# The first layer of a two-layer network as one interleaved program instead of six blocks

## What was changed

The six blocks of the first layer become one block, `first`, after the pattern of `second`. Batch 0 is prepared ahead of the heads. The feed-forward, norm, latents and keys of batch b (b = 1..3) run as side items in the 15 head steps before its first head; the second feed-forward, the last norm, logits, routing and scatter of batch b run in the steps after its last head; batch 3's fall behind the last head. The layer norm's application moves from DVE to GpSimd. The loops of the old `tiles` are unrolled.

In a head, the two large query tiles (3 and 2) keep their low halves on DVE. Tile 3's high half stays on GpSimd, tile 2's goes to ScalarE. For tiles 0 and 1 GpSimd normalises p in place, ScalarE makes the high half, GpSimd subtracts for the low half. DVE's reciprocal of head n moves to the end of step n. The output matmuls follow 4 steps behind instead of 6, with 2 transposed buffers instead of 3.

The blank fills of DRAM (4 of 1.4 MB for rows, 20 of up to 512 KB for sums) of layer one now go out between the transposes of the first 24 head pairs. In `second` they go out at heads 16 to 39 instead of 0 to 23, and the scatter waits for the 4 row fills only.

```diff
+def first(nc, d, G, sem, sb, ps):
+    LAG, TB, RO = 4, 2, 3
+    END = N + 22
+    def prep_at(b):
+        return H * b - 15
+    def post_at(b):
+        return H * b + H + LAG
...
+            for n in range(END):            # tensor
+                if n % 2 == 0 and 0 <= n - LAG < N:
+                    outputs((n - LAG) // 2)
+                if n < N:
+                    scores(n)
+                if n + 2 < N:
+                    project(n + 2)
+                if n % 2 == 1 and 0 <= n - LAG - 1 < N:
+                    add_output((n - LAG - 1) // 2)
+                for item in side_items(n):
+                    side(item)
...
+            def p_high(n):                  # scalar
+                act.wait_ge(scale_ready, n + 1)
+                act.activation(split_part(n, 2, 0), p_tile(n, 2), ACT.Copy, scale=rinv_s[n % 2][:, 2:3]).then_inc(hi_act, 1)
+                act.wait_ge(p_normed, n + 1)
+                for i in (0, 1):
+                    act.activation(split_part(n, i, 0), p_tile(n, i), ACT.Copy).then_inc(hi_act, 1)
...
+            for n in range(END):
+                early(n)
+                if 0 <= n - 1 < N:
+                    p_high(n - 1)
+                if n % 2 == 0 and 0 <= n - LAG < N:
+                    outputs((n - LAG) // 2)
+                if n < N:
+                    exps(n)
+                if n + 2 < N:
+                    project(n + 2)
...
+            def p_low(n, i):                # vector
+                if not 0 <= n < N:
+                    return
+                if i == 3:
+                    dve.wait_ge(hi_pool, n + 1)
+                else:
+                    dve.wait_ge(hi_act, 3 * n + 1)
+                dve.scalar_tensor_tensor(split_part(n, i, 1), p_tile(n, i), rinv_s[n % 2][:, i:i + 1], split_part(n, i, 0),
+                                         ALU.mult, ALU.subtract).then_inc(lo_dve, 1)
...
+            def late(n):
+                for b in range(B):
+                    a, r = n - prep_at(b), n - post_at(b)
+                    if b:
+                        if a == 0:
+                            measure((IN, b))
+                        if a == 2:
+                            quantise((IN, b))
+                        if a == 5:
+                            measure((MID, b))
...
+            for n in range(END):
+                early(n)
+                p_low(n - 1, 3)
+                if n % 2 == 0 and 0 <= n - LAG < N:
+                    outputs((n - LAG) // 2)
+                if n < N:
+                    maxima(n)
+                p_low(n - 1, 2)
+                if n + 2 < N:
+                    project(n + 2)
+                if n < N:
+                    inverse(n)
+                if n % 2 == 1 and 0 <= n - LAG - 1 < N:
+                    add((n - LAG - 1) // 2)
+                late(n)
...
+            def scale_p(n):                 # gpsimd
+                par, m = n % 2, n // 2
+                pool.wait_ge(rinv_ready, n + 1)
+                if m >= 2:
+                    pool.wait_ge(landed[m % TB], 16 * PIECES * ((m - 2) // TB + 1))
+                pool.tensor_scalar(rinv_s[par][:, :], rinv[par][:, :], P_SCALE, None, ALU.mult).then_inc(scale_ready, 1)
+                pool.tensor_scalar(split_part(n, 3, 0), p_tile(n, 3), rinv[par][:, 3:4], P_SCALE, ALU.mult, ALU.mult).then_inc(hi_pool, 1)
+                for i in (0, 1):
+                    last = pool.tensor_scalar(p_tile(n, i), p_tile(n, i), rinv[par][:, i:i + 1], P_SCALE, ALU.mult, ALU.mult)
+                last.then_inc(p_normed, 1)
+
+            def p_low(n):
+                for k, i in enumerate((0, 1)):
+                    pool.wait_ge(hi_act, 3 * n + 2 + k)
+                    pool.tensor_tensor(split_part(n, i, 1), p_tile(n, i), split_part(n, i, 0), ALU.subtract).then_inc(lo_pool, 1)
...
+            for n in range(END):
+                if 0 <= n - 1 < N:
+                    p_low(n - 1)
+                early(n)
+                if n < N:
+                    scale_p(n)
+                late(n)
+                for b in range(B - 1):
+                    i = n - post_at(b) - 15
+                    if 0 <= i < 16:
+                        scatter(b, i)
...
 def second(nc, d, G, sem, sb, ps):
-                if n < BLANKS:
-                    fill_blanks(sp, d, G, 1, filled, (n,))
+                if H <= n < H + BLANKS:
+                    fill_blanks(sp, d, G, 1, filled_rows, filled_sums, (n - H,))
-                        pool.wait_ge(filled, 16 * BLANKS)
+                        pool.wait_ge(filled_rows, 16 * 4)
...
-                    prepare(nc, d, G, A, sem, sb, ps)
-                    tiles(nc, d, G, sem, sb, ps, "f", ffn=True, norm=False)
-                    absorb(nc, d, G, A, sem, sb, ps)
-                tiles(nc, d, G, sem, sb, ps, "a", latent=True)
-                attention(nc, d, G, sem, sb, ps, "l0", latent=True)
-            tiles(nc, d, G, sem, sb, ps, "b", ffn=True, route=1)
+        first(nc, d, G, sem, sb, ps)
         experts(nc, d, G, sem, sb, ps, "m0", 0)
```

More of the change, by code:

```diff
@@ L30 @@
 E_OLD, E, INTER, CAP, TOPK = 128, 48, 96, 96, 8
-KG = 4
 SLOTS = E * CAP
@@ L40 @@
 O_SCALE = 16.0
-FREE = 1
 Q_AT = {3: 0, 2: 512, 0: 896, 1: 1024}
 CAUSAL = 1280
[L52 to L73, removed]
 class Chain:
@@ L92, in end, with fill_blanks @@
         assert self.n == self.per, self.n
-def fill_blanks(eng, d, G, moe, filled, parts):
+def fill_blanks(eng, d, G, moe, filled_rows, filled_sums, parts):
     E_STEP = E // 4
@@ L101, in fill_blanks @@
             rows = d["rows"][moe].rearrange("(e s) i -> s e i", s=CAP)[:, i * E_STEP:(i + 1) * E_STEP]
-            eng.dma_start(rows, G["blank_rows"][:, :, :].to_broadcast([CAP, E_STEP, ROW])).then_inc(filled, 16)
+            eng.dma_start(rows, G["blank_rows"][:, :, :].to_broadcast([CAP, E_STEP, ROW])).then_inc(filled_rows, 16)
         else:
@@ L107, in fill_blanks @@
                 eng.dma_start(to[a * S:(a + 1) * S].rearrange("(p r) i -> p r i", p=P),
-                              G["blank_sums"][:, :].unsqueeze(1).to_broadcast([P, TPB, D])).then_inc(filled, 16)
+                              G["blank_sums"][:, :].unsqueeze(1).to_broadcast([P, TPB, D])).then_inc(filled_sums, 16)
             else:
-                eng.dma_start(to[T:T + CAP], G["blank_sums"][0:CAP, :]).then_inc(filled, 16)
+                eng.dma_start(to[T:T + CAP], G["blank_sums"][0:CAP, :]).then_inc(filled_sums, 16)
@@ L113 @@
 BLANKS = 4 + 5 * ACCS
[L116 to L199, removed]
@@ L202, in absorbed_weights @@
[L202 to L216, removed]
-    sp.dma_start(G["c_norm"][:, :], d["c_norm"]).then_inc(loaded["kva"], 16)
-    kvb = d["kvb"].rearrange("(h r) l -> r h l", r=NOPE + DV)
-    sp.dma_start(A["wq_raw"][:, :, :], d["wq"].rearrange("(h r) i -> r h i", r=NOPE + ROPE)[0:NOPE]).then_inc(loaded["wq"], 16)
-    sp.dma_start(A["wk_raw"][:, :, :], kvb[0:NOPE]).then_inc(loaded["wk"], 16)
-    sp.dma_start(A["wpe_raw"][:, :, :], d["wpeT"].rearrange("(k p) q -> p k q", p=P)).then_inc(loaded["wpe"], 16)
-    sp.dma_start(A["wv_raw"][:, :, :], kvb[NOPE:NOPE + DV]).then_inc(loaded["wv"], 16)
-    sp.dma_start(A["wo_raw"][:, :, :], d["woT"].rearrange("(h r) o -> r h o", r=DV)).then_inc(loaded["wo"], 16)
@@ L226, in absorb @@
-def absorb(nc, d, G, A, sem, sb, ps):
-    loaded = A["loaded"]
-    rot_made, rot_mm, rot_sq, pe_mm = sem("rot_made"), sem("rot_mm"), sem("rot_sq"), sem("rope_mm")
-    swap0, swap1, chain = sem("swap_zeroed"), sem("swap_made"), sem("absorb_chain")
-    filled, high, done = sem("absorb_filled"), sem("absorb_high"), sem("absorb_done")
-    q_w, vo_w, kv_w = G["q_w"], G["vo_w"], G["kv_w"]
-    HPB = 4
-    with ExitStack() as c, nc.Block("absorb") as block:
-        wq, wk, wv, wo, wpe, kva, kpe = (A[f"{n}_raw"] for n in ("wq", "wk", "wv", "wo", "wpe", "kva", "kpe"))
-        cs = A["cs"]
-        swap = sb("swap", [ROPE, ROPE], F32, c)
-        rot = sb("rot", [ROPE, ROPE], F32, c)
-        rr = sb("rr", [ROPE, ROPE], F32, c)
-        bank = [ps(f"ab{i}", [P, 512], F32, c) for i in range(4)]
-        rp = ps("rp", [P, 4, ROPE], F32, c)
-        @block.sync
-        def _(sp):
-            fill_blanks(sp, d, G, 0, G["filled"], range(0, 8))
-        @block.gpsimd
-        def _(pool):
-            pool.memset(swap[:, :], 0.0).then_inc(swap0, 1)
-            pool.wait_ge(swap0, 1)
-            half = ROPE // 2
-            pool.affine_select(out=swap[:, :], in_=swap[:, :], compare_op=ALU.not_equal, fill=-1.0, base=half,
-                               pattern=[[-1, ROPE]], channel_multiplier=1).then_inc(swap0, 1)
-            pool.wait_ge(swap0, 2)
-            pool.affine_select(out=swap[:, :], in_=swap[:, :], compare_op=ALU.not_equal, fill=1.0, base=-half,
-                               pattern=[[-1, ROPE]], channel_multiplier=1).then_inc(swap1, 1)
-        @block.tensor
-        def _(pe):
-            pe.wait_ge(rot_made, 1)
```

(136 more changed lines are left out.)

1511 lines of the change are left out of this document (841 added, 670 removed).

## The computation

```python
# x: 4 batches of 512 tokens, 256 wide
x = x + 0.5 * ffn(layernorm(x))          # ternary x_q (threshold 0.33) @ (ternary w + rram)
x = x + latent_attention(layernorm(x))   # 16 heads, causal, keys and values from a 64-wide latent + rope
x = x + 0.5 * ffn(layernorm(x))
x = x + 0.5 * moe(layernorm(x))          # top 8 of 48 kept experts, capacity 96 tokens each
x = x + attention(layernorm(x))          # 16 heads of 128, causal
x = x + 0.5 * moe(layernorm(x))
```

## Baseline

| what | before |
|---|---|
| median of 3 runs | 1590.29 us |
| profiled execution, its span | 1587.26 us, 1585.5 us |
| PE, DVE, ACT, POOL busy | 1138.3, 1104.5, 686.0, 651.2 us |
| granted TensorE clock, mean | 0.862 |
| old blocks ahead of attention | 0 to about 148 us |
| attention of layer one | about 148 to 458 us |
| `tiles b` to the first expert transposes | about 458 to 607 us |
| PE, DVE, ACT, POOL busy in 200 to 240 us | 40.00, 40.00, 24.76, 24.24 us |

### One profiled run, no edit

One profiled execution on the slowest core, in us unless ns is written; L12 is line 12 of the kernel. 1 busy time (PEld: TensorE's weight loads), 2 busy tenths in 40 slices (PEclk: granted clock), 3 DMA queues, 4 the chain that ended last, 5 costly groups with the idle time before them and its releaser, 6 DMA issues. The chain is left out here.

```text
span 1585.5 us, 28683 instructions
## 1 busy us (share of the span) xinstructions
PE 1138.3 (72%) x10132; PEld 799.5 (50%) x10132; DVE 1104.5 (70%) x2516; ACT 686.0 (43%) x1729; POOL 651.2 (41%) x897
## 2 busy tenths in 40 slices
PE   1744899999965403660787899999998999816640
PEld 1632566666644303560354566666666666616540
DVE  4554999999968624662666878887887777536634
ACT  0233665656532204540544555545555554315520
POOL 1031655655542470773222332334554442104770
PEclk9766999999997556775898999999999999957865
DMA  8470788888860128985498877545564444339968
GB/s 233 136 229 1 134 137 134 143 134 141 137 110 1 44 100 207 226 167 115 96 198 177 190 160 149 110 67 109 139 129 93 84 77 72 68 85 219 220 97 267
DMA packets 474073, 211.58 MB, mean 133 GB/s; under 512 B 353013, under 2 KB 471331, under 8 KB 473936
## 3 DMA queue, kind: packets, MB, share of 16 engines
q1 hardware_dynamic: 458864, 189.01, 57.2%
q0 software_dynamic: 15072, 20.81, 6.8%
HBM read 74.04 MB, written 54.64 MB: 81 GB/s over the span
## 5 line engine op out<-in xcount | busy, mean ns | idle before, releaser
L1827 ACT ACTIVATE p_<-s_ps_,nmax_ 128x512 f32<-128x512 f32 (+3 forms) x256 | 131.4, 525 | 116.0 <-DVE nmax_ L1912 115.9
L1278 ACT ACTIVATE p<-s_ps,nmax 128x512 f32<-128x512 f32 (+3 forms) x256 | 131.4, 525 | 102.9 <-DVE nmax L1320 102.9
L1398 POOL TENSOR_SCALAR p_hl<-p,rinv 128x512 f16<-128x512 f32 (+3 forms) x256 | 165.2, 645 | 22.0
L2109 POOL TENSOR_SCALAR p_hl_<-p_,rinv_ 128x512 f16<-128x512 f32 (+3 forms) x256 | 162.3, 634 | 22.1
L2107 POOL TENSOR_SCALAR rinv_s_<-rinv_ 128x4 f32<-128x4 f32 x64 | 15.6, 244 | 344.6 <-DVE rinv_ L1917 254.2
L1926 DVE SCALAR_TENSOR_TENSOR p_hl_<-p_,rinv_s_,p_hl_ 128x512 f16<-128x512 f32 (+3 forms) x256 | 139.5, 565 | 23.2 <-POOL p_hl_ L2109 23.2
L1333 DVE SCALAR_TENSOR_TENSOR p_hl<-p,rinv_s,p_hl 128x512 f16<-128x512 f32 (+3 forms) x256 | 142.2, 613 | 1.5 <-POOL p_hl L1398 1.5
L1709 PE MATMUL o_ps_<-pT_,v 128*128 128x512 f16 (+3 forms) x768 | 118.6, 306 | 26.5 <-DMA pT_<-p_hl_ 17.2
L1185 PE MATMUL s_ps<-kT,qT 128*128 128x512 f16 (+3 forms) x768 | 131.0, 300 | 8.4 <-ACT p L1278 8.4
L1695 PE MATMUL s_ps_<-kTh,qT_ 128*128 128x512 f16 (+3 forms) x768 | 129.2, 300 | 6.3 <-DVE kTh L1906 6.3
L1709 PEld LDWEIGHTS o_ps_<-pT_,v 128*128 128x128 f16 x768 | 72.7, 99 | 83.0 <-DMA pT_<-p_hl_ 20.2
(11 more groups left out here) (296 smaller groups left out, 2520.7 us busy)
## 6 DMA issues: line engine op xcount, KB each, us to landing
sums<-blank_sums SPq DMA_DIRECT2D x32, 512.0 KB, 4.9
rows<-blank_rows SPq DMA_DIRECT2D x8, 1386.0 KB, 10.1
gu<-gupT SPq DMA_DIRECT2D x48, 192.0 KB, 5.8
gu_<-gupT SPq DMA_DIRECT2D x48, 192.0 KB, 6.6
sums_sb<-sums SPq DMA_DIRECT2D x16, 512.0 KB, 5.5
y<-sums SPq DMA_DIRECT2D x16, 512.0 KB, 8.8
xs<-rows SPq DMA_DIRECT2D x12, 462.0 KB, 5.2
xs_<-rows SPq DMA_DIRECT2D x12, 462.0 KB, 5.4
```

Source lines behind the costliest of these rows:

```text
L1278: act.activation(p[par][:, Q_AT[i]:Q_AT[i] + cols], s_ps[:, Q_AT[i]:Q_AT[i] + cols], ACT.Exp, bias=nmax[par][:, i:i + 1], accum_out=total[ ...
L1398: pool.tensor_scalar(split_part(n, i, 0), p[par][:, Q_AT[i]:Q_AT[i] + (i + 1) * P], rinv[par][:, i:i + 1], P_SCALE, ALU.mult, ALU.mult).th ...
L1827: act.activation(p[par][:, Q_AT[i]:Q_AT[i] + cols], s_ps[:, Q_AT[i]:Q_AT[i] + cols], ACT.Exp, bias=nmax[par][:, i:i + 1], accum_out=total[ ...
L2109: pool.tensor_scalar(split_part(n, i, 0), p[par][:, Q_AT[i]:Q_AT[i] + (i + 1) * P], rinv[par][:, i:i + 1], P_SCALE, ALU.mult, ALU.mult).th ...
```

## A guess before measuring

It took a serial head loop over VectorE, ScalarE and GpSimd to bound the first layer: 1590 - 155 + 173 - 12 = 1596 us, with uncounted waits 1602 us, 8 times in 10 between 1550 and 1655.

## Measured

New time over old: 1.043, so slower.

The change makes the kernel slower: 1659.12 us (median of 4 runs, 1656.63 to 1665.71) against 1590.9 us of the kernel before in the same runs, a ratio of 1.043 (95% interval 1.040 to 1.047). The profiled execution took 1657.23 us with a span of 1655.5 us; that span is 70.0 us longer than before's 1585.5.

The account below looks back on a forecast made before the run.

Parts of the forecast that it names:

- Opening and tail: First layer, ahead of and behind the heads: preparing only batch 0 and finishing only batch 3 removes about 155 us.
- The second layer: Second layer: blank fills leave the first 16 heads, where GpSimd and PE wait for transposes, giving back about 12 us.
- relieving VectorE gains nothing: First layer's heads: one loop over VectorE, ScalarE and GpSimd takes 7.0 us a head, 448 us, so freeing VectorE gains nothing.
- GpSimd's first high half: Loop of the first layer's heads: GpSimd's first high half takes 1.1 us, from 2.86 us for all four.
- the path through ScalarE: First layer's heads: ScalarE's new high halves wait for GpSimd's normed tiles and give the same period, 7.0 us a head.
- half an oT low 0.35: Last term of the first layer's head loop: half of an oT low half per head, 0.35 us.
- the side work adds some 35 us: First layer's heads: side work partly fills idle time; long VectorE items (statistics, routing) exceed the 1.5 us gap, adding some 35 us.
- the 483 forecast: First layer's heads, loop and side work together: about 483 us instead of 310.
- the forecast 173 us added: First layer's heads: 173 us added, from about 483 us instead of 310.

## Afterwards

### Why the prediction was right on the direction and wrong on the size

**The main cause.** The prediction was 1602 us, between 1550 and 1655, with slower at 0.54, little more than even. The change is slower, 1659.12 against 1590.9 us, because it lengthens the 64 heads of the first layer from 302.5 to 544.8 us, by 242.3 us, and so spends more than the 160.7 us that it saves ahead of them and behind them. VectorE has only 34.8 us more work there than before and is idle for 212.5 us instead of 5.0, so most of the lengthening is waiting. Two reasons were tested, both in the order and placing of work. First, the new head step (from one reciprocal of the softmax sums to the next) is one chain over VectorE, GpSimd and ScalarE with nearly nothing of the next head beside it: steps free of side work, called plain here, take 6.65 and 8.67 us in turn instead of 4.5 and 5.0. Second, the layer norms of the side work were put on GpSimd, ahead of its scaling of the probabilities p, for 4.9 us plus 1.1 for the root. Taking back the first, with the old head step in the interleaved program and the output matmuls 6 steps behind instead of 4, gave 1612.04 us; taking back the second alone gave 1626.55 us; both gave 1571.12 us, 1.3% under the kernel before, with heads of 451.7 us. So these two account for 93.1 of the 242.3 us, more than the 68 us by which the change lost; the other 149.2 us stay in that last run (see the end of this part).

**Opening and tail: right.** The prediction took 155 us off for preparing one batch instead of four ahead of the heads and finishing one behind them. That was 70 us ahead (from 148 to 78) and 85 us behind (from 149 to 64). Measured: 80.5 us before the first score and 80.2 us between the layers, 160.7 us; the two parts were off by 10 us up and 5 us down.

**The second layer: right.** It took 12 us off for the blank fills that leave the first 16 heads. The stretch of the second layer's scores shrank by 12.0 us, from 599.2 to 587.2, and GpSimd's wait on transposes in its first 140 us from 75.1 to 6.6 us. The fills were not moved in a run by themselves, but nothing else changed inside the second layer, and in the six experiments the stretch took 585.3 to 587.1 us.

**That relieving VectorE gains nothing because the head step becomes a loop: right, but the loop was cut too short.** The prediction added up one loop through the reciprocal, GpSimd's first high half and VectorE's first low half to 7.0 us a head, 448 us. The odd steps, which have no oT, came to 6.65 us, and the sum without its oT term gives 6.7 too. That agreement is in part luck. GpSimd's first high half took 0.69 us and not the 1.1 us taken from four of them together, and the loop that was added up is not the one that binds. In an odd step the exponentials started 1.34 us behind the maxima instead of 0.79, behind ScalarE's high halves; by the loop through VectorE's low half alone the step would take about 6.0 us (an estimate: the 6.59 us of that step less these 0.55). What binds is the path through ScalarE, which the prediction called equal in period.

The step that failed is "half an oT low 0.35", the price of oT (the attention output, which ScalarE and VectorE split into halves in every second step). In even steps the oT costs 2.0 us more than an odd step, not 0.7. ScalarE's high half of oT stands in its list behind the high halves of p, which wait for GpSimd's norming of p (1.48 us); VectorE then waits 1.95 us, with the maxima behind it. The prediction saw the path through ScalarE but did not follow oT along it. Moving oT's high half ahead in ScalarE's list, and nothing else, brought plain even steps to between 6.65 and 6.72 us and the kernel to 1619.76 us. Over the 63 steps between the reciprocals the plain part is 32 x 6.65 + 31 x 8.67 = 482 us, some 34 us more than the 448 forecast.

The Trainium skill, "Perfetto Trace Analysis", section "Tensor Engine Instruction (MATMUL, LD_WEIGHTS)", says that the execution queues of VectorE, ScalarE and GpSimd are strictly first in, first out. The trace agrees: the output matmuls that oT reads had ended by 170.3 us and ScalarE then sat idle twice, for 1.23 and 1.74 us, yet oT's copy started at 174.79 us, behind a copy that waited for GpSimd.

**That the side work adds some 35 us, for VectorE's long items alone: wrong.** The reciprocals lie 543.6 us apart from first to last, so 62 us are left beyond the plain steps. About 11 us are one wait for the first transposes (one step of 19.4 us). Most of the rest is GpSimd's norm, which the prediction didn't cost at all: it counted side items on VectorE, from where the norm had just been taken. With twelve norms given back to VectorE the heads took 513.7 us instead of 544.8.

Together these are the miss: the heads took 62 us more than the 483 forecast, 34 in the plain steps and 27 in the side work, and they had taken 302.5 us before and not 310, so the forecast 173 us added were 242.

**Two rivals.** Contention on DMA is not the cause: its share fell from 0.87 to 0.43 in the same 40 us, and PE's waits for transposes add up to 31.8 us, of which 16.0 are the one at the start. The granted clock is not either: its mean over the heads fell from 1.00 to 0.87, with PE busy 385.85 of 544.8 us instead of 294.11 of 302.5, and a mean score matmul went from 300 to 345 ns, but VectorE's maxima waited for PE only 3.2 us in all.

**What was believed in between and fell.** After the first trace the author held that the serial order was the whole loss, and expected about 1505 us from the new split in a pipelined order (maxima of the next head ahead of the low halves, ScalarE's high halves behind its query copy). It gave 1633.37 us: odd plain steps of 4.95 us, and side work that no longer finds holes to run in, about 165 us of it beyond the shortest steps instead of 62. The serial step had hidden much of the side work. The same shows with the old head step: plain steps of 4.53 and 4.85 us, and yet 486.1 us for the heads. The price of the head step and of the side work can't simply be added.

**What the side work costs, and what stays open.** With both causes taken back the heads still take 451.7 us, 149.2 us more than before, nearly all that opening and tail give back. This is the whole stretch of that run (its bounds and length; busy us of PE, its weight loads, VectorE, ScalarE and GpSimd; then granted clock, DMA share, GB/s):

```profile
66.80:518.50 451.70, 363.51 (x2914) 223.24 (x2915) 382.30 (x942) 213.40 (x638) 245.50 (x373) 0.92 0.65 133
```

VectorE is busy for 382.30 us instead of the 297.50 of before, so 84.8 of the 149.2 us are side work that it has to do somewhere; the other 64.4 us are idle time on VectorE (69.4 us instead of 5.0). Which waits make up these 64 us, and what the 6-step lag of this run or the 2 transposed buffers instead of 3 are worth by themselves, wasn't tried.

### What to carry to other kernels

Before moving work off a full engine, follow the values of one step through every engine's list, item by item, and look at what stands ahead of each: a copy that only waits in line behind a slow engine's result cost 2 us in every second step here. The price of side work put into the gaps of a loop is not only its busy time but also the wait it causes for that engine's next item: twelve norms stood ahead of GpSimd's scaling of p, which the other engines waited for, and moving them to VectorE, which was idle for 212.5 us, shortened the heads by 31 us. When an interleaving loses, put back the old inner step inside it and measure: here that told what the head step lost from what the side work loses.

### What the runs showed of the hardware that was not expected

GpSimd is uneven by operation more than by columns. Its high half of 128x512 elements (two factors, one per row and one constant, 16-bit output) took 0.75 us on average among the heads, while the norm of 128x256 elements (subtract and multiply with two per-row operands, 32-bit output) took 1.22 us; VectorE took 0.52 us for that same norm in the run that gave it the norm. It is not the output type: GpSimd's norming of p over 128x256 elements, with two factors and a 32-bit output, took 0.52 us too. Whether the subtraction or the second per-row operand makes the difference wasn't tried. The Trainium skill, "GPSIMD Engine Reference", section "Engine selection", advises VectorE for elementwise work but has GpSimd "roughly line-rate" for one-input operations. These two traces disagree for the norm, which reads one tile and two per-row operands: GpSimd took 2.3 times as long as VectorE.
